# Value sums and maxima at later steps, values without the key-mask product, output rows leaving one iteration later

## The chip, the cores and the metric

One core of a Trainium2 chip runs the kernel. The metric is the device time of one execution in microseconds; the median of the runs before is 420.64 (420.29 to 420.75).

## What is computed

Cross attention with 16 heads over 8 batches of 512 rows and 256 columns, then a residual and a normalisation of each row:

```python
Q = relu(queries @ Wq.T + bq)      # queries = x
K = relu(keys @ Wk.T + bk)         # keys = values = ctx
V = relu(values @ Wv.T + bv)
scores = einsum('bhqd,bhkd->bhqk', Qh, Kh) / sqrt(dh)
key_mask = sign(abs(keys.sum(-1)))
scores = where(key_mask == 0.0, NEG, scores)     # then causal, NEG above the diagonal
attn = softmax(scores) * query_mask
out = einsum('bhqk,bhkd->bhqd', attn, Vh) + queries
return gamma * (out - mean) / (std + EPS) + beta
```

## The kernel before

The kernel computes the scores twice. For the first time in rows of queries (scores, L916), for VectorE's maxima of each row (step_max, L720); the second time transposed (scores_t, L936), with the maxima as an added row of the product's operand, so that ScalarE's exponential can write probabilities straight away (exponentials, L557) and TensorE can multiply them with the values (products, L976). Both are split in 20 steps of a batch. The transposed steps run 16 steps behind (LAG), so a batch's transposed step 0 runs at its own step 16, and step 10 at step 6 of the next iteration.

The outer loop is for t in range(B + 1) with 20 steps each, and every engine has it in its own program, in order; semaphores join them. "Iteration t" below is one such pass and starts with scores(t, 0) on TensorE. After the scores of a step, TensorE does at most one side job, by the table SIDE (L50): V 0 to 3, K 0 and 1, Q 0 and 1 are projections of the next batch (b = t + 1), KM transposes the row of masked keys, O transposes outputs, M transposes the row maxima, VS multiplies the sum of the values with ones. All side jobs share the PSUM tile ps_side, so each waits until the one before has been read (held, L873). The projections K and Q are made of high and low parts of their inputs; in_high comes from ScalarE (input_high, L584, at steps 3 and 8, IN_STEPS), in_low from GpSimd (input_low, L442), and side waits for all four pieces of in_low (L892).

GpSimd does, in the order written out at L520 to L545: low("Q", t, 1), residual(t - 2, 3), input_low("K"), addend(t - 1), residual(t - 1, 0), input_low("Q"), residual(t - 1, 1), low("K", b, 0), low("Q", b, 0), value_sum(b), residual(t - 1, 2), low("K", b, 1), values(b), leave(t - 2). value_sum adds the bias to v_raw, clips it at zero and adds up the four row tiles; values multiplies with the key mask into v_op, the operand of the products; leave multiplies a batch's y by gamma, adds beta and issues the DMA to the output. The residual with i = 3 is what VectorE's statistics (normalise, steps 0 and 1, at L792) wait for, at step 3 (NORM, L59).

The DMA queue on SP is in order too (L367 to L388): it copies the maxima rows (stack_maxima, L340) ahead of later parts of the operands. The transposed steps 0 and 10 wait for these rows (max_in, L939). In iteration 0 ScalarE also fills rows of the stacks (fix_rows, eight calls, FIX_STEPS), and reads V into v_raw (evacuate, L596).

## Time and profile before

| | us |
|---|---|
| median of three runs | 420.64 |
| the profiled execution's own time | 424.02 |
| its span | 422.1 |
| TensorE busy | 367.4 (87%) |
| VectorE busy | 315.4 (75%) |
| ScalarE busy | 290.5 (69%) |
| GpSimd busy | 287.1 (68%) |

The mean granted clock of TensorE over the profiled execution is 0.939 of full speed; most of what lacks lies in the first 57 us. PE is TensorE's matmuls, PEld its weight loads, DVE is VectorE, ACT ScalarE, POOL GpSimd, SPq a DMA issued on SyncE's queue. Iterations 1 to 7 start at 67.56, 110.55, 154.26, 199.84, 245.39, 292.02 and 337.57 us in this trace. A share of busy time says little here: each engine's idle time depends on who waits for whom, and that is read by iteration.

### The profile page before, as it was taken

The page shows a single profiled execution, that of the slowest core. Times are in us where ns is not written, and L with a number is a line of the kernel's source. Part 1 is how long each engine was busy: PE and PEld are TensorE (multiplying, and loading weights), DVE is VectorE, ACT ScalarE, POOL GpSimd, SP SyncE. Part 2 cuts the span into 40 slices and gives each one's busy share as a digit, 9 for nine tenths or more (in the row PEclk, how much of TensorE's full clock was granted, in tenths as well). Part 3 has the DMA queues.
Part 4 walks back from the last instruction along what each step waited for, and adds up shares of the span by engine and source line. Part 5 has one row for each costly group of instructions (what it writes and reads, how often), then busy time and mean ns, then how long its engine had stood idle before and what let it go on. Part 6 is the DMA issues. An engine that isn't in the chain of part 4 may idle for free.

```text
span 422.1 us, 10177 instructions
## 1 busy us (share of the span) xinstructions
PE 367.4 (87%) x3860; PEld 221.3 (52%) x3860; DVE 315.4 (75%) x636; ACT 290.5 (69%) x374; POOL 287.1 (68%) x431
## 2 busy tenths in 40 slices
PE   8668599999999999899989998999989987887850
PEld 7345366656565655556555565566555544443420
DVE  4545477676789886988698877877698859887836
ACT  5278948777777776778767875777777864577641
POOL 6785358666857598839984898659983995105860
PEclk9955689999999999999999998999999997999995
DMA  5685045233522345133514253233513232000111
GB/s 187 139 220 156 0 155 179 79 100 130 177 79 86 121 137 171 51 114 115 181 54 128 82 179 126 72 134 128 180 50 104 68 126 68 2 2 5 51 50 51
DMA packets 28768, 44.70 MB, mean 106 GB/s; under 512 B 4496, under 2 KB 11280, under 8 KB 28720
## 3 DMA queue, kind: packets, MB, share of 16 engines
q1 hardware_dynamic: 26096, 39.07, 28.7%
q0 software_dynamic: 1328, 3.81, 3.2%
q10 hardware_dynamic: 1296, 1.18, 1.0%
q8 instruction: 30, 0.49, 0.5%
q14 instruction: 18, 0.15, 0.1%
HBM read 13.76 MB, written 4.19 MB: 43 GB/s over the span
## 4 chain that ended last, share of the span: by engine, by line
PE 34%; POOL 24%; DVE 19%; ACT 11%; issue 8%; SPq 2%; DMA 1%; POOLq 0%; DVEq 0%; ACTq 0%
DVE block_max L725 9%; PE ps_o L988 8%; PE ps_s L933 6%; PE ps_side L895 5%; PE ps_t L957 4%; POOL v_raw L458 4%; ACT probs L565 4%; POOL y L506 3%; POOL y L503 3%; POOL v_raw L455 3%; PE ps_side L878 3%; POOL v_op L472 3%; ACT stack_Q L639 2%; PE ps_s L965 2%; PE ps_side L912 2%
## 5 line engine op out<-in xcount | busy, mean ns | idle before, releaser
L725 DVE TENSOR_REDUCE block_max<-ps_s 128x8 f32<-128x1024 f32 x160 | 194.4, 1219 | 49.1 <-PE ps_s L965 47.7
L565 ACT ACTIVATE probs<-ps_t 128x1024 f32<-128x1024 f32 x150 | 153.4, 1023 | 75.0 <-PE ps_t L965 73.7
L988 PE MATMUL ps_o<-probs,v_op 128*32 128x512 f32 (+3 forms) x1024 | 89.7, 445 | 5.5 <-ACT probs L565 5.5
L933 PE MATMUL ps_s<-stack_K,stack_Q 53*128 53x384 f32 (+3 forms) x512 | 85.3, 393 | 8.3 <-DMA stack_Q<-parts_q 5.4
L933 PEld LDWEIGHTS ps_s<-stack_K,stack_Q 53*128 53x128 f32 x512 | 43.9, 199 | 67.4 <-issue 53.7
L957 PE MATMUL ps_t<-stack_Q,stack_K 55*128 55x384 f32 (+2 forms) x480 | 66.3, 334 | 7.0 <-ACT probs L565 6.9
L496 POOL TENSOR_TENSOR acc<-acc,base 128x256 f32<-128x256 f32 x31 | 22.7, 731 | 42.1 <-DVE acc L768 41.0
L957 PEld LDWEIGHTS ps_t<-stack_Q,stack_K 55*128 55x128 f32 x480 | 41.1, 189 | 14.9 <-ACT probs L565 13.3
L965 PE MATMUL ps_s<-triangle,select 64*128 64x128 bf16 (+1 forms) x680 | 47.4, 219 | 0.0
L439 POOL TENSOR_TENSOR parts_q<-proj_q,parts_q 128x256 fp32r<-128x256 f32 x30 | 21.2, 729 | 26.4 <-ACT parts_q L594 26.3
L965 PE MATMUL ps_t<-triangle,select 64*128 64x128 bf16 (+1 forms) x600 | 38.6, 207 | 0.0
L988 PEld LDWEIGHTS ps_o<-probs,v_op 128*32 128x32 f32 x1024 | 23.5, 108 | 26.7 <-issue 16.6
L878 PE MATMUL ps_side<-wv_sb,ctxT_sb 128*128 128x257 f32 x112 | 35.4, 443 | 1.2 <-ACT v_sum L620 0.9
L965 PEld LDWEIGHTS ps_s<-triangle,select 64*128 64x128 bf16 x680 | 20.8, 100 | 18.6 <-issue 13.0
L458 POOL TENSOR_SCALAR v_raw<-v_raw 128x256 f32<-128x256 f32 x32 | 28.0, 900 | 3.3 <-DVE no_key L718 2.7
L447 POOL TENSOR_TENSOR in_low_K<-ctxT_sb,in_high_K 128x256 fp32r<-128x256 f32 x28 | 19.5, 724 | 8.7 <-ACT in_high_K L586 8.7
L439 POOL TENSOR_TENSOR parts_k<-proj_k,parts_k 128x256 fp32r<-128x256 f32 x28 | 20.0, 735 | 6.5 <-ACT parts_k L594 6.5
L447 POOL TENSOR_TENSOR in_low_Q<-xT_sb,in_high_Q 128x256 fp32r<-128x256 f32 x28 | 19.7, 735 | 6.6 <-ACT in_high_Q L586 6.5
L878 PEld LDWEIGHTS ps_side<-wv_sb,ctxT_sb 128*128 128x128 f32 x112 | 21.0, 208 | 6.1 <-ACT v_sum L620 1.1
L490 POOL TENSOR_TENSOR base<-base,x_sb 128x256 f32<-128x256 f32 x32 | 22.5, 732 | 0.6
L572 ACT ACTIVATE oT<-ps_o,least_denom 128x512 f32<-128x512 f32 x32 | 21.8, 682 | 1.4 <-PE ps_o L988 1.4
L792 DVE BATCH_NORM_STATS2 stats<-acc 128x6 f32<-128x256 f32 x32 | 11.8, 415 | 14.6 <-POOL acc L496 14.5
(135 smaller groups left out, 613.5 us busy)
## 6 DMA issues: line engine op xcount, KB each, us to landing
stack_K<-parts_k SPq DMA_DIRECT2D x96, 128.0 KB, 2.8
stack_Q<-parts_q SPq DMA_DIRECT2D x92, 128.0 KB, 2.7
ctxT_sb<-in_ctxT SPq DMA_DIRECT2D x8, 512.0 KB, 3.5
xT_sb<-in_xT SPq DMA_DIRECT2D x8, 512.0 KB, 4.2
x_sb<-in_x SPq DMA_DIRECT2D x8, 512.0 KB, 3.5
out<-y POOLq DMA_DIRECT2D x7, 512.0 KB, 4.9
stack_Q<-parts_q ACTq DMA_DIRECT2D x4, 128.0 KB, 5.1
stack_K<-no_key_row SPq DMA_DIRECT2D x32, 8.0 KB
```

Of the source, the lines that this page charges most:

```text
L439: g.tensor_tensor(parts[o][:, 1, c], proj[o][:, c], parts[o][:, 0, c].bitcast(F32), ALU.subtract)\
L447: g.tensor_tensor(low_of[o][:, c, h], in_sb[o][:, c, h], high_of[o][:, c, h].bitcast(F32), ALU.subtract)\
L458: steps.add(g.tensor_scalar(v_raw[:, q, 0:D], v_raw[:, q, 0:D], 0.0, None, ALU.max))
L490: g.tensor_tensor(base[:, q, :], base[:, q, :], x_sb[b % 2][:, q, :], ALU.add).then_inc(base_ready, 1)
L496: g.tensor_tensor(acc[b % 2][:, :, cols], acc[b % 2][:, :, cols], base[:, :, cols], ALU.add)\
L565: nc.scalar.activation(probs[:, slot:slot + 2, :], t_banks(b, j)[:], ACT.Exp, scale=SCALE).then_inc(p_ready, 1)
L725: v.tensor_reduce(dst, ps_s[n % 2][:].rearrange("p b (c k) -> p b c k", k=P), AX.X, ALU.max)\
L878: last = mm(bank[:, 0:D + 1], ctxT_sb[:, c, i * P:(i + 1) * P], wv_sb[:, c, :], start=(c == 0), stop=(c == KC - 1))
L933: mm(banks[:, s, c:c + w], q_s[rows, pair, tile * P:(tile + 1) * P], k_s[rows, pair, 0:w], start=(k == 0), stop=False, skip_group_check=True)
L957: mm(banks[:, s, c:c + w], k_s[rows, pair, tile * P:(tile + 1) * P], q_s[rows, pair, S - w:S], start=(k == 0), stop=False, skip_group_chec ...
L965: last = mm(diagonals(banks[:, s, :], columns, e), select[rows, e, :], triangle[rows, side, :].unsqueeze(1).to_broadcast([SUB, len(columns ...
L988: last = mm(ps_o[r * VC:(r + 1) * VC, S - w:S], v_op[b % 2][:, tile, 4 * group + r, :], probs[:, slot, c:c + w], start=(tile == 0), stop=( ...
```

## The change

- The table SIDE puts M 1 at step 3 instead of 1, M 0 at 13 instead of 11, VS at 18 instead of 6. The last pass (t = B) has a table of its own.
- values(b) no longer multiplies by the key mask: it writes max(v_raw, 0) into v_op, and the column of ones is set once at the start (blank_values). The key mask and its operation on VectorE go. Masked keys are still taken out of the scores by the added row.
- add_bias(b) is a function of its own and stays where value_sum stood; values(b) comes ahead of low("K", b, 1), value_sum(b) behind it, and it adds up pieces of v_op.
- leave comes one iteration later, behind input_low("K"): leave(t - 3) for t >= 3.
- At the start the order on GpSimd is low("Q", 0, 1), blank_values(0), values(0), value_sum(0).
- ScalarE's reading of V 0 waits for v_op_ready and mask_ready, and no longer for v_sum_ready.

```diff
--- before.py
+++ after.py
@@ -47,8 +47,10 @@
 
 
 
-SIDE = {0: ("O", 3), 1: ("M", 1), 2: ("V", 0), 4: ("V", 1), 5: ("O", 0), 6: ("VS", 0), 7: ("V", 2), 9: ("K", 0),
-        10: ("O", 1), 11: ("M", 0), 12: ("Q", 0), 14: ("V", 3), 15: ("O", 2), 16: ("KM", 0), 17: ("K", 1), 19: ("Q", 1)}
+SIDE = {0: ("O", 3), 2: ("V", 0), 3: ("M", 1), 4: ("V", 1), 5: ("O", 0), 7: ("V", 2), 9: ("K", 0), 10: ("O", 1),
+        12: ("Q", 0), 13: ("M", 0), 14: ("V", 3), 15: ("O", 2), 16: ("KM", 0), 17: ("K", 1), 18: ("VS", 0), 19: ("Q", 1)}
+
+SIDE_END = {0: ("O", 3), 1: ("M", 1), 5: ("O", 0), 10: ("O", 1), 15: ("O", 2), 18: ("O", 3)}
 BACK = {("O", 0): 1, ("O", 1): 1, ("O", 2): 1, ("O", 3): 2, ("M", 1): 1}
 FIX_STEPS = {5: ("K", 1, 0), 7: ("Q", 1, 0), 8: ("K", 1, 1), 9: ("Q", 1, 1)}
 LAST_STEP = 18
@@ -163,7 +165,6 @@
         parts = {"K": sb("parts_k", [P, PARTS, S], F32R), "Q": sb("parts_q", [P, PARTS, S], F32R)}
         stack = {o: [sb(f"stack_{o}{i}", [P, PAIRS, S], F32R) for i in range(2)] for o in "KQ"}
         v_raw = sb("v_raw", [P, NT, D + 1], F32)
-        key_mask = sb("key_mask", [P, NT], F32)
         no_key = sb("no_key", [P, NT], BF16)
         no_key_row = sb("no_key_row", [1, S], F32)
         v_sum_in = sb("v_sum_in", [P, 2, D], F32)
@@ -255,7 +256,7 @@
         N_CONST = 7
         N_W = 2 * 16
         N_BLANK = 5
-        LOW, V_OP = 2, NT + 1
+        LOW, V_OP = 2, NT
         WARM = 14
         FIRST_BANK = {("K", 0): ps_side[:], ("Q", 0): ps_o[:], ("K", 1): ps_t[:, 0, :], ("Q", 1): ps_t[:, 1, :],
                       ("V", 0): ps_s[0][:, 0, :], ("V", 1): ps_s[0][:, 1, :], ("V", 2): ps_s[1][:, 0, :],
@@ -269,7 +270,7 @@
 
             if (t, m) == (B, LAST_STEP):
                 return ("O", GROUPS - 1), B - 1
-            job = SIDE.get(m)
+            job = (SIDE if t < B else SIDE_END).get(m)
             b = batch_of(job, t) if job else -1
             return (job, b) if 0 <= b < B else (None, b)
 
@@ -448,33 +449,35 @@
                             .then_inc(in_low[o], 1)
 
             def value_sum(b):
-                pool.wait_ge(read["V"], nth("V", b, NT - 1))
-                pool.wait_ge(mask_ready, 2 * (b + 1))
-                if b >= 1:
-                    for q in range(NT):
-                        steps.add(g.tensor_tensor(v_raw[:, q, 0:D], v_raw[:, q, 0:D], bv_sb[:, 0:D], ALU.add))
-                    steps.wait()
-                for q in range(NT):
-                    steps.add(g.tensor_scalar(v_raw[:, q, 0:D], v_raw[:, q, 0:D], 0.0, None, ALU.max))
-                steps.wait()
+                clipped = v_op[b % 2][:, :, :, 0:DH]
+                pool.wait_ge(v_op_ready, V_OP * (b + 1))
                 if b >= 1:
                     pool.wait_ge(made["VS"], nth("VS", b - 1))
                 for q in range(2):
-                    steps.add(g.tensor_tensor(v_sum_in[:, q, :], v_raw[:, q, 0:D], v_raw[:, 2 + q, 0:D], ALU.add))
+                    steps.add(g.tensor_tensor(v_sum_in[:, q, :].rearrange("p (h d) -> p h d", d=DH), clipped[:, q],
+                                              clipped[:, 2 + q], ALU.add))
                 steps.wait()
                 g.tensor_tensor(v_sum_in[:, 0, :], v_sum_in[:, 0, :], v_sum_in[:, 1, :], ALU.add)\
                     .then_inc(v_sum_ready, 1)
 
+            def add_bias(b):
+                pool.wait_ge(read["V"], nth("V", b, NT - 1))
+                pool.wait_ge(mask_ready, b + 1)
+                for q in range(NT):
+                    steps.add(g.tensor_tensor(v_raw[:, q, 0:D], v_raw[:, q, 0:D], bv_sb[:, 0:D], ALU.add))
+
             def values(b):
+
                 if b >= 2:
                     pool.wait_ge(pv_done, (b - 1) * GROUPS * PV_STEPS)
                 for q in range(NT):
-                    g.tensor_tensor(v_op[b % 2][:, q, :, 0:DH], v_raw[:, q, 0:D].rearrange("p (h d) -> p h d", d=DH),
-                                    key_mask[:, q:q + 1].unsqueeze(2).to_broadcast([P, H, DH]), ALU.mult)\
-                        .then_inc(v_op_ready, 1)
-                g.tensor_copy(v_op[b % 2][:, :, :, DH:DH + 1],
-                              key_mask[:].unsqueeze(2).unsqueeze(3).to_broadcast([P, NT, H, 1])
-                              ).then_inc(v_op_ready, 1)
+                    g.tensor_scalar(v_op[b % 2][:, q, :, 0:DH], v_raw[:, q, 0:D].rearrange("p (h d) -> p h d", d=DH),
+                                    0.0, None, ALU.max).then_inc(v_op_ready, 1)
+
+            def blank_values(i):
+
+                steps.done(g.memset(v_op[i][:], 0.0))
+                steps.done(g.memset(v_op[i][:, :, :, DH:DH + 1], 1.0))
 
             def addend(b):
 
@@ -507,16 +510,17 @@
                 pool.wait_ge(y_scaled, (b + 1) * NT)
                 pool.dma_start(out[b].rearrange("(n p) d -> p n d", p=P), y[:]).then_inc(out_done, 16)
 
+            low("Q", 0, 1)
+            blank_values(0)
+            pool.wait_ge(read["V"], NT)
+            values(0)
             value_sum(0)
-            steps.done(g.memset(v_op[0][:], 0.0))
-            low("Q", 0, 1)
-            values(0)
             max_ones(pool, 1)
             for o in "KQ":
                 pool.wait_ge(w_high_ready, 1 if o == "K" else 2)
                 g.tensor_tensor(w_low[o][:], w_sb[o][:], w_high[o][:].bitcast(F32), ALU.subtract)\
                     .then_inc(w_low_ready, 1)
-            steps.done(g.memset(v_op[1][:], 0.0))
+            blank_values(1)
             for t in range(B):
                 b = t + 1
                 if t >= 1:
@@ -525,6 +529,8 @@
                     residual(t - 2, 3)
                 if b < B:
                     input_low("K", b)
+                if t >= 3:
+                    leave(t - 3)
                 if t >= 1:
                     addend(t - 1)
                     residual(t - 1, 0)
@@ -535,14 +541,14 @@
                 if b < B:
                     low("K", b, 0)
                     low("Q", b, 0)
-                    value_sum(b)
+                    add_bias(b)
                 if t >= 1:
                     residual(t - 1, 2)
                 if b < B:
+                    steps.wait()
+                    values(b)
                     low("K", b, 1)
-                    values(b)
-                if 2 <= t < B - 1:
-                    leave(t - 2)
+                    value_sum(b)
             residual(B - 2, 3)
             leave(B - 3)
             addend(B - 1)
@@ -601,9 +607,8 @@
                 act.wait_ge(made[kind], nth(kind, b, i))
                 if kind == "V":
                     if i == 0:
-                        act.wait_ge(mask_ready, 2 * b)
+                        act.wait_ge(mask_ready, b)
                         act.wait_ge(v_op_ready, V_OP * b)
-                        act.wait_ge(v_sum_ready, b)
                     nc.scalar.activation(v_raw[:, i, :], ps_side[:, 0:D + 1], ACT.Copy).then_inc(read[kind], 1)
                 elif kind == "M":
                     if b >= 1:
@@ -712,9 +717,7 @@
             def key_masks(b):
                 dve.wait_ge(read["V"], nth("V", b, NT - 1))
                 if b >= 1:
-                    dve.wait_ge(v_op_ready, V_OP * b)
                     dve.wait_ge(made["KM"], nth("KM", b - 1))
-                v.tensor_scalar(key_mask[:], v_raw[:, :, D], 0.0, None, ALU.not_equal).then_inc(mask_ready, 1)
                 v.tensor_scalar(no_key[:], v_raw[:, :, D], 0.0, NO_KEY, ALU.is_equal, ALU.mult).then_inc(mask_ready, 1)
 
             def step_max(b, m):
@@ -895,7 +898,7 @@
                                 last = mm(bank, w[kind][:, c, cols], a[kind][:, c, :], start=(c == 0 and k == 0),
                                           stop=(c == KC - 1 and k == 2))
                 elif kind == "KM":
-                    pe.wait_ge(mask_ready, 2 * (b + 1))
+                    pe.wait_ge(mask_ready, b + 1)
                     for n_tile in range(NT):
                         last = mm(bank[0:1, n_tile * P:(n_tile + 1) * P], no_key[:, n_tile:n_tile + 1], ident_b[:],
                                   start=True, stop=True)
```

## Rows read from the trace of the kernel before

**Rows 1.** Iterations 2, 3, 5: length, busy of PE, PEld, DVE, ACT, POOL; clock; DMA.
```profile
110.55:154.26 43.71, 42.83 (x482) 26.05 (x481) 37.80 (x77) 33.64 (x46) 29.72 (x46) 1.00 0.33 112
154.26:199.84 45.58, 42.81 (x482) 25.98 (x481) 37.77 (x77) 33.91 (x47) 36.03 (x55) 1.00 0.37 118
...
245.39:292.02 46.63, 44.64 (x481) 26.92 (x480) 36.74 (x77) 33.79 (x47) 36.05 (x55) 0.96 0.36 117
```

**Rows 2.** Chain that ended last, around step 0 of iteration 4: start, us, what.
```profile
204.94 2.78 POOL y L506 x4
...
210.29 0.70 POOL acc L496
```

**Rows 3.** Timeline of TensorE, iteration 4: start, us, what, [idle before it, and who ended it].
```profile
182.72 0.50 PE L895 MATMUL ps_side<-in_high_Q,w_high_Q 128*128 128x512 f32 x1
...
199.84 0.50 PE L933 MATMUL ps_s<-stack_K,stack_Q 53*128 53x512 f32 x2
...
212.94 0.51 PE L933 MATMUL ps_s<-stack_K,stack_Q 53*128 53x384 f32 x4 [0.33 <-DVE block_max L725]
215.56 0.70 PE L904 MATMUL ps_side<-v_sum_in,ones 128*128 128x256 f32 x2 [1.06 <-DVE acc L768]
...
227.22 0.30 PE L907 MATMUL ps_side<-ident,max_parts 128*64 128x128 f32 x1 [0.73 <-DVE acc L768]
```

**Rows 4.** Timeline of GpSimd, iteration 4.
```profile
202.07 2.79 POOL L503 TENSOR_TENSOR y<-y,gamma_sb 128x256 f32<-128x256 f32 x4
...
208.88 1.41 POOL L439 TENSOR_TENSOR parts_q<-proj_q,parts_q 128x256 fp32r<-128x256 f32 x2
...
210.94 2.78 POOL L447 TENSOR_TENSOR in_low_K<-ctxT_sb,in_high_K 128x256 fp32r<-128x256 f32 x4
215.13 0.24 POOL L482 TENSOR_SCALAR uniform<-factor 128x4 f32<-128x4 f32 x1 [1.41 <-DVE factor L765]
...
221.49 2.81 POOL L447 TENSOR_TENSOR in_low_Q<-xT_sb,in_high_Q 128x256 fp32r<-128x256 f32 x4
```

**Rows 5.** Timeline of ScalarE, iteration 4, step 3.
```profile
208.16 1.05 ACT L586 ACTIVATE in_high_K<-ctxT_sb 128x1024 fp32r<-128x1024 f32 x1
```

**Rows 6.** Timeline of GpSimd, start of iteration 2.
```profile
113.20 1.42 POOL L439 TENSOR_TENSOR parts_q<-proj_q,parts_q 128x256 fp32r<-128x256 f32 x2 [0.40 <-ACT parts_q L594]
```

**Rows 7.** Timeline, iteration 0: issues of the maxima rows, and their product.
```profile
55.79 1.39 SPq L343 DMA_DIRECT2D stack_Q<-max_rows  x2
...
59.23 0.44 PE L957 MATMUL ps_t<-stack_Q,stack_K 55*128 55x512 f32 x2
```

**Rows 8.** Start and iteration 0: line L458 (ns min/median/max), then timelines.
```profile
L458 POOL TENSOR_SCALAR v_raw<-v_raw x32: 834/850/2526, 15.1 to 332.3; 128x256 f32<-128x256 f32 x32
...
14.80 2.54 DVE L285 CAST stack_K<-fixed_k 4x2048 fp32r<-4x2048 f32 x2
...
25.40 1.41 POOL L439 TENSOR_TENSOR parts_q<-proj_q,parts_q 128x256 fp32r<-128x256 f32 x2 [1.53 <-ACT parts_q L594]
...
30.04 0.37 ACT L607 ACTIVATE v_raw<-ps_side 128x257 f32<-128x257 f32 x1
50.60 0.69 ACT L581 ACTIVATE proj_k<-ps_side,bk_sb 128x512 f32<-128x512 f32 x1
...
52.55 0.79 PE L895 MATMUL ps_side<-in_high_Q,w_high_Q 128*128 128x512 f32 x1
```

**Rows 9.** Timeline of TensorE, iteration 7: scores of steps 4, 9 and 14.
```profile
345.53 0.50 PE L933 MATMUL ps_s<-stack_K,stack_Q 53*128 53x256 f32 x4
...
359.75 0.79 PE L933 MATMUL ps_s<-stack_K,stack_Q 53*128 53x256 f32 x4
...
369.89 0.50 PE L933 MATMUL ps_s<-stack_K,stack_Q 53*128 53x256 f32 x4
```

**Rows 10.** Two-microsecond stretches at the gaps of iterations 4 and 5; as rows 1.
```profile
214.00:216.00 2.00, 0.94 (x10) 0.30 (x4) 1.93 (x5) 1.56 (x2) 0.78 (x2) 1.00 0.00 0
...
262.00:264.00 2.00, 2.00 (x15) 1.29 (x15) 1.97 (x6) 0.93 (x2) 1.92 (x4) 0.50 0.00 0
```

## The prediction

> **What bounds the kernel now.** I first read the busy times by iteration [rows 1]. An iteration is one pass of the outer loop over t: 20 steps of TensorE. Iteration 2 takes 43.7 us; iteration 3 takes 45.6 (4 and 6 the same), with the same 42.8 us of TensorE work. So something adds 1.9 us per iteration from t = 3 on, and it starts just when the first output leaves at the end of iteration 2. The chain that ended last says what [rows 2]: it runs over GpSimd's value work, then y (the leaving of a batch), then a residual, and only then to VectorE. The reader should see that the leaving is no side work: it stands ahead of the residual for which VectorE's statistics at step 3 wait. TensorE's own gaps in iteration 4 (199.84 to 245.39) are the other end of that [rows 3]: 0.33 us at step 6 and 1.06 before the value sum's product, both behind VectorE, and 0.73 at the product of the maxima. In iteration 2 the whole idle time is 43.7 - 42.8 = 0.9 us [rows 1]; so 43.3 us is about what a full iteration costs if only the wait for the maxima (some 0.4 there) goes.
>
> **Where the leaving goes.** leave(t - 3) now stands behind input_low("K") and ahead of addend, residual(t - 1, 0) and input_low("Q"). The product Q of step 12 waits for all of input_low("Q"). GpSimd works in order, so I add the queue up from its own rows of iteration 4, in times from step 0 of the iteration:
> - input_high("K") on ScalarE ends at 208.16 + 1.05 = 209.2, 9.4 after step 0 [rows 3, 5]. The product of the maxima no longer stands ahead (0.25 us, and 0.2 of wait by the difference of steps): 8.9.
> - input_low("K"): from 210.94, 2.75. leave with the issue of its DMA: 202.07 to 208.88, 6.8. addend and residual(t - 1, 0): 215.13 to 221.49, 6.4. input_low("Q"): 2.8 [rows 4]. The sum is 18.75.
> - So Q can start 27.7 us after step 0. Before, it was ready at 224.3, 24.5 after step 0, and TensorE came at 182.72 + 45.55 = 228.27, at 28.4 [rows 3, 4]; the 1.4 us for which GpSimd waited for the factors are used up now.
> - TensorE without its gaps would be at Q after 28.4 - 0.33 - 1.06 - 0.73 - 0.2 (gaps), - 0.9 (maxima and values sum, now behind Q), about 24.9 to 25.2 us.
> So TensorE meets a new gap of 2.5 to 2.8 us ahead of Q, in iterations 3 to 6 (b = t + 1 has to be below 8). From Q to the next step 0 it takes 199.84 - 182.72 = 17.1 us [rows 3], plus 0.25 for the maxima and 0.65 for the value sum, which moved there: 18.0. An iteration is 27.7 + 18.0 = 45.7 us where it was 45.55. The queue of GpSimd stays the bound; only its closing edge moves, from the statistics to Q. For four iterations: +0.4 us (bounds -0.8 and +1.6, if each term of the queue is 0.1 off).
>
> **The values.** The product with the key mask (four of 0.62 us and a copy of 0.30) goes; the maximum writes v_op directly. These 2.5 us were on the old chain. On the new one they are not: between Q of one iteration and input_high("K") of the next, GpSimd is no longer late (without leave, at the start of iteration 2, its low("Q", b, 1) waits 0.40 us for ScalarE [rows 6]), so they become idle time of GpSimd. I cost them at nothing; the new gap at Q covers them. The step of the sum moves, with its four operations, behind low("K", b, 1), and its product from 6 to 18: both have over ten steps before addend reads them: nothing. ScalarE's values 0 now waits for v_op_ready only, far ahead in all iterations but the first.
>
> **The maxima.** Their product at 3 and 13 in place of 1 and 11 leaves three steps to the transposed scores that need the row (6 and 16), where there were five. At 3: the product ends 7.7 after step 0, ScalarE first finishes the exponentials and input_high (8.6), copies until 8.9; SP issues two DMAs of 0.66 each [rows 7], so the second starts at 9.6. How long it takes to land isn't shown. From above it is bounded by iteration 0: the two issues begin at 55.79, the second about 56.5, and the product that needs them starts at 59.23 without a wait for them [rows 7], so at most 2.7. That gives 12.3, against about 12.6 at which TensorE arrives: no gap, with 0.3 us in hand. At 13, behind the new gap, the slack is larger. I take 0 per iteration; the bounds are 0 and 0.8. In exchange no product of maxima stands right behind O 1 at step 11, where it waited for VectorE's reading of O (0.73 us in iteration 4 [rows 3], some 0.4 in iteration 2): -0.4 for iteration 2.
>
> **Iteration 0.** ScalarE's copy of V 0 (30.04) now waits for values(0), which comes behind low("Q", 0, 1) and both memsets: 25.40 + 1.4 + 1.8 + 0.3, and four maxima of 0.83 [rows 8], ends at 32.4. ScalarE's eight fix_rows follow it one behind the other, so K is read 1.2 us later than at 50.60 + 0.69 [rows 8] (the value sum's copy, 0.4, no longer stands there, and V 1 waits 1.5). But Q at 52.55 stood behind the product of the maxima, which is gone: both come to 52.5. Then come the maxima, 0.3, the product V 3 held by their copy, 0.1, the wait for the row of maxima at step 16, 0.4 (0 to 0.9), and the value sum's product at 18, 0.6: +1.4 us (0.4 to 3).
> The four first maxima are a place where two readings differ. In the trace one of them took 2526 ns, the others about 834 [rows 8], and it ran beside VectorE's copy from 14.80. I take 834, as nothing but maxima from PSUM runs on VectorE at 29 us.
> The Trainium skill (SBUF — State Buffer, "SBUF: two separate sides") says that VectorE in a two-port mode and GpSimd lock each other out for a whole instruction, which fits this row; if it were a first use of the code instead, iteration 0 would be 1.7 us longer.
>
> **Iteration 7** has no projections, so no new gap, and leave(4) runs in GpSimd's idle time. Step 4 starts at 345.53, step 9 at 359.75: 14.2 us, where the next five steps take 10.1 [rows 9]. The 4.1 us are two waits of 0.80 and 1.07 behind the late residual, and 2.2 for a stretch at half clock. All of it goes: -4.1.
>
> **The clock.** TensorE's granted clock fell to 0.50 (1.2 GHz) twice in the steady part: at about 262 after the gaps of 0.35 and 1.07 in iteration 5, and at about 353 to 360 after those of iteration 7 (the first is in [rows 10]). Iterations 3, 4 and 6 had gaps as large and no fall (iteration 4: [rows 10]). The fall cost iteration 5 1.1 us, against its neighbours [rows 1]. The new gap is one piece of 2.5 us or more, four times, and TensorE has Q's six matmuls and full steps right behind it. I take it that it brings a fall each time, at 1.1 to 1.65 us (half of the 3.3 us at half clock in iteration 5): 1.35 each, +5.4.
> The Trainium skill (TensorE: Matmul & The Clock Gate, "What's actually happening") has the clock fall only after a window idle throughout. The falls after gaps of 1.07 us with work around them speak against this here.
>
> **The sum**, against the profiled execution's own time, 424.0 (span 422.1 and 1.9 around it): +1.4 (t = 0), -0.4 (t = 2), +0.4 (t = 3 to 6), -1.1 (the old fall in t = 5), -4.1 (t = 7), +5.4 (new falls) = 425.6. The median, 420.6, is 3.4 lower than that execution; its two falls of the clock are worth 1.1 + 2.2 = 3.3, so the timed runs probably had none. Counted from the median: +1.4 - 0.4 + 0.4 - 1.9 + 5.4 = 425.5. I forecast 425.5.
>
> **Rivals.**
> A (chance 0.56): as summed, most of the four new gaps with a fall of the clock: 425.5, by itself 423 to 427.5.
> B (0.22): the clock stays up. Place: the new gap ahead of Q in t = 3 to 6; price 5.4 less: 420.1, by bounds 418.5 to 421.8. For it: three of four gaps of 1.4 us in sum brought no fall. Against: the new one is twice that and in one piece. It decides as soon as fewer than one in four falls. Same 0.14, faster 0.08. This is also what the skill's rule on idle windows would give.
> C (0.06): the leaving is hidden and the iterations run at TensorE's pace. Place: GpSimd between input_high("K") and Q; it decides if the queue there is shorter than 16 us instead of 18.75. Then t = 3 to 6 take 43.3 each: 4 x 2.3 = 9.1 less than before, and 420.6 + 1.4 - 0.4 - 9.1 - 1.9 = 410.6. Against it stand all rows of the queue.
> D (0.08): the row of maxima lands late, 0.8 us in some 13 places, half of it hidden by the gap: A plus 4 to 6, 430.
> E (0.08): falls in one or two iterations: 422 to 423.
>
> What this kernel's measurement can tell from no change is about 0.2%, 0.8 us: 419.8 to 421.5. Slower: A, D and E, 0.72; same 0.14; faster B's low part and C, 0.14. The range 419.0 to 428.5 leaves out C, most of D and little of B.
>
> **What would show it.** In the profile after: GpSimd's in_low_Q ending 27.7 us after step 0 in t = 3 to 6, and a gap of TensorE of 2.5 to 2.8 us ahead of L895's Q, released by GpSimd's in_low_Q; no wait of VectorE's statistics for the residual; clock 0.50 for some 3 us behind each gap; iteration 7 some 10 us per five steps throughout; iteration 0 some 1.4 us longer. A gap at Q under 1 us, or DMA stack_Q<-max_rows as a releaser, would prove the queue's or the maxima's sum wrong.

## The result and the profile after

The changed kernel takes 429.50 us (427.03 to 431.95) where the kernel before takes 420.69 (420.29 to 424.16) beside it: a ratio of 1.019 (1.011 to 1.027). A second measurement of the same kernel, with 11 runs of before beside it, gives 1.018 (1.014 to 1.023), so the change costs about 8 us. The ratios are made of fast executions alone, which matters mainly in experiment 1, where two of its twelve were in a slower state. The profiled execution is 429.94 with a span of 427.2 and a mean granted clock of 0.948, against 424.02, 422.1 and 0.939 before: there the difference is 5.9 us, and it is taken apart below.

The page's busy times, the row of the granted clock in 40 slices, and the shares of the chain that ended last, after:

```profile
PE 369.4 (86%) x3860; PEld 222.7 (52%) x3860; DVE 319.6 (75%) x628; ACT 291.5 (68%) x374; POOL 267.9 (63%) x393
...
PEclk9969589999999999999998999989998999999995
...
PE 47%; POOL 19%; ACT 14%; issue 12%; DVE 4%; SPq 2%; DMA 2%; ACTq 0%; POOLq 0%; DVEq 0%
```

GpSimd has 38 instructions and 19 us of work less than before, and the kernel is slower: that work was not the limit. VectorE's share of the chain is 4% (19% before), and in the steady part the clock shows 8 tenths in three slices of 10.7 us, one in each of iterations 4, 5 and 6.

Iterations 1 to 6 after, as [rows 1]:

```profile
69.62:113.16 43.54, 42.70 (x478) 25.75 (x478) 30.59 (x49) 32.06 (x42) 26.75 (x40) 1.00 0.35 118
113.16:157.39 44.23, 43.39 (x482) 26.24 (x481) 37.52 (x76) 33.86 (x46) 27.49 (x41) 1.00 0.33 111
157.39:203.57 46.18, 43.38 (x482) 26.25 (x481) 38.64 (x76) 33.89 (x47) 33.82 (x50) 1.00 0.37 117
203.57:251.23 47.66, 44.90 (x482) 27.18 (x481) 38.70 (x76) 33.89 (x47) 33.76 (x50) 0.96 0.36 114
251.23:298.88 47.65, 44.89 (x481) 27.16 (x480) 38.69 (x76) 33.88 (x47) 33.76 (x50) 0.96 0.36 114
298.88:346.53 47.65, 44.89 (x481) 27.09 (x481) 38.66 (x76) 33.88 (x47) 33.74 (x50) 0.96 0.32 102
```

Three levels stand in it. Without leave an iteration takes 44.23 (t = 2), with leave 46.18 (t = 3), and with a clock of 0.96 on top 47.65 (t = 4 to 6). Before, t = 2 took 43.71 [rows 1]: even without leave, 0.5 us were added. Iteration by iteration, after minus before, from the starts (those of before stand in the section on its time and profile, those of after in the rows above):

| | t=0 | t=1 | t=2 | t=3 | t=4 | t=5 | t=6 | t=7 and end | outside the span | sum |
|---|---|---|---|---|---|---|---|---|---|---|
| us | +2.1 | +0.5 | +0.5 | +0.6 | +2.1 | +1.0 | +2.1 | -3.9 | +0.8 | +5.9 |

The new queue of GpSimd in iteration 3 (step 0 at 157.39), from the chain that ended last:

```profile
166.68 2.80 POOL in_low_K L448 x4
169.48 2.77 POOL y L506 x4
...
172.31 2.81 POOL y L509 x4
...
176.67 2.34 POOL base L488 x4
...
179.08 2.81 POOL base L493 x4
...
183.40 2.10 POOL in_low_Q L448 x3
```

and TensorE at Q behind it, in iteration 3, with TensorE's waits over the whole span (us in total, times, longest):

```profile
185.63 0.47 PE L898 MATMUL ps_side<-in_high_Q,w_high_Q 128*128 128x512 f32 x1 [1.95 <-POOL in_low_Q L448]
```
```profile
PE ps_side L898 <- POOL in_low_Q L448: 7.7, 4, 2.0
...
PE ps_side L898 <- POOL in_low_K L448: 4.8, 1, 4.8
...
PE ps_side L898 <- ACT proj_k L587: 2.2, 1, 2.2
```

The queue starts 9.29 after step 0 and ends at 185.50, so 18.8 later; TensorE starts Q 28.24 after step 0. What comes behind the gap is the second part. Two-microsecond stretches at the gap of iteration 4, then at the gap of iteration 3, columns as [rows 1]:

```profile
230.00:232.00 2.00, 0.21 (x1) 0.24 (x2) 1.97 (x4) 0.93 (x1) 2.00 (x4) 1.00 1.07 322
232.00:234.00 2.00, 2.00 (x6) 1.15 (x5) 1.01 (x2) 0.00 (x0) 1.71 (x3) 0.60 0.56 121
234.00:236.00 2.00, 2.00 (x21) 1.57 (x24) 0.31 (x1) 0.78 (x2) 0.00 (x0) 0.54 0.35 114
184.00:186.00 2.00, 0.37 (x2) 0.36 (x3) 1.97 (x4) 0.75 (x1) 2.00 (x4) 1.00 1.10 315
186.00:188.00 2.00, 2.00 (x20) 1.46 (x20) 0.86 (x2) 0.69 (x1) 1.58 (x3) 1.00 0.59 108
```

Behind the same gap the granted clock is at 0.60 and 0.54 in one iteration (mostly the lower level, 1.2 GHz: six matmuls in 2 us) and at 1.00 in the other (20 matmuls). I call the first a fall of the clock. It costs 47.65 - 46.18 = 1.47 us.

The third part is small and repeats in every iteration. With M and VS moved, steps 1, 6 and 11 have no side job. Step 12 of iteration 2 after (TensorE, then ScalarE), and the same place before:

```profile
138.19 0.50 PE L936 MATMUL ps_s<-stack_K,stack_Q 53*128 53x512 f32 x2
138.81 0.51 PE L960 MATMUL ps_t<-stack_Q,stack_K 55*128 55x512 f32 x2
```
```profile
137.73 1.02 ACT L571 ACTIVATE probs<-ps_t 128x1024 f32<-128x1024 f32 x1 [0.95 <-PE ps_t L968]
```
```profile
136.33 0.50 PE L933 MATMUL ps_s<-stack_K,stack_Q 53*128 53x512 f32 x2
136.67 0.40 PE L957 MATMUL ps_t<-stack_Q,stack_K 55*128 55x512 f32 x2
```

After, the transposed product starts 0.06 us after the exponential's end (137.73 + 1.02 = 138.75), 0.62 behind the scores; before, 0.34 behind them, with the exponential over for 0.47 (it ended at 136.20). A step without a side job ends earlier, and the next one waits for ScalarE to empty ps_t. Step 7 of iteration 2 after, behind the emptied step 6, shows the same: 0.62 behind the scores (0.33 before), 0.06 behind the end of ScalarE's exponential at 128.13. So does step 2 (0.62 against 0.38).

```profile
127.57 0.50 PE L936 MATMUL ps_s<-stack_K,stack_Q 53*128 53x512 f32 x2
128.19 0.50 PE L960 MATMUL ps_t<-stack_Q,stack_K 55*128 55x512 f32 x2
```

The three waits are 0.24, 0.29 and 0.28 longer than before, 0.8 us together. By the starts of the steps of iteration 2, steps 1, 6 and 11 are shorter by 0.25, 0.63 and 0.69, and steps 2, 3, 4, 7, 12, 13 and 18 longer by 0.09, 0.22, 0.15, 0.34, 0.40, 0.25 and 0.64: 2.09 - 1.57 = +0.52.

Iteration 0: ScalarE's copy of V 0, the first K of iteration 0 and the product that needs the row of maxima:

```profile
32.16 0.39 ACT L612 ACTIVATE v_raw<-ps_side 128x257 f32<-128x257 f32 x1 [2.17 <-POOL v_op L474]
```
```profile
43.25 0.76 PE L898 MATMUL ps_side<-in_high_K,w_high_K 128*128 128x512 f32 x1 [4.78 <-POOL in_low_K L448]
...
59.03 0.51 PE L960 MATMUL ps_t<-stack_Q,stack_K 55*128 55x512 f32 x2 [0.86 <-DMA stack_Q<-max_rows]
```

The +2.1 of iteration 0 is the figure of this one execution. Iteration 1 starts at 69.62 here; in four other profiled executions with the same program up to there it starts at 68.95 (experiment 12), 71.69, 71.91 and 71.82 (experiments 1, 2 and 4). In the last three the granted clock is 0.50 to 0.54 from 50 to 68 us, here 0.75 and 0.79. Why it differs isn't shown.

### The profile page after: what moved, and what is told of

The parts are those of the page before. It is cut to its first block, busy times and chain, and to the rows that moved or that the text cites. A ratio compares the mean times of both kernels' runs of the same rounds, so it can differ in the third digit from the quotient of the medians.

```text
span 427.2 us, 10130 instructions
## 1 busy us (share of the span) xinstructions
PE 369.4 (86%) x3860; PEld 222.7 (52%) x3860; DVE 319.6 (75%) x628; ACT 291.5 (68%) x374; POOL 267.9 (63%) x393
## 4 chain that ended last, share of the span: by engine, by line
PE 47%; POOL 19%; ACT 14%; issue 12%; DVE 4%; SPq 2%; DMA 2%; ACTq 0%; POOLq 0%; DVEq 0%
PE ps_o L991 10%; PE ps_side L898 10%; PE ps_s L936 7%; PE ps_t L960 7%; ACT probs L571 6%; PE ps_side L881 3%; PE ps_side L915 3%; POOL y L509 3%; POOL base L493 3%; POOL in_low_K L448 3%; POOL y L506 3%; POOL in_low_Q L448 3%; PE ps_s L968 2%; ACT stack_Q L644 2%; POOL base L488 2%
## 5 line engine op out<-in xcount | busy, mean ns | idle before, releaser
L936 PE MATMUL ps_s<-stack_K,stack_Q 53*128 53x384 f32 (+3 forms) x512 | 83.7, 386 | 8.7 <-DMA stack_Q<-parts_q 5.2
L960 PE MATMUL ps_t<-stack_Q,stack_K 55*128 55x384 f32 (+2 forms) x480 | 68.0, 341 | 9.1 <-ACT probs L571 5.5
L936 PEld LDWEIGHTS ps_s<-stack_K,stack_Q 53*128 53x128 f32 x512 | 43.0, 195 | 57.2 <-issue 42.1
L881 PE MATMUL ps_side<-wv_sb,ctxT_sb 128*128 128x257 f32 x112 | 32.8, 416 | 1.9 <-ACT v_raw L612 1.4
L474 POOL TENSOR_SCALAR v_op<-v_raw 128x256 f32<-128x256 f32 x32 | 26.4, 852 | 0.2
L467 POOL TENSOR_TENSOR v_raw<-v_raw,bv_sb 128x256 f32<-128x256 f32 x28 | 18.2, 684 | 7.5 <-DVE no_key L721 7.5
L881 PEld LDWEIGHTS ps_side<-wv_sb,ctxT_sb 128*128 128x128 f32 x112 | 19.5, 194 | 6.3 <-ACT v_raw L612 1.7
L766 DVE RECIPROCAL recip<-ps_side 128x16 f32<-128x16 f32 x32 | 8.2, 256 | 19.0 <-PE ps_side L915 19.0
```

The lines of the kernel that those rows point to most:

```text
L474: g.tensor_scalar(v_op[b % 2][:, q, :, 0:DH], v_raw[:, q, 0:D].rearrange("p (h d) -> p h d", d=DH), 0.0, None, ALU.max).then_inc(v_op_read ...
L881: last = mm(bank[:, 0:D + 1], ctxT_sb[:, c, i * P:(i + 1) * P], wv_sb[:, c, :], start=(c == 0), stop=(c == KC - 1))
L936: mm(banks[:, s, c:c + w], q_s[rows, pair, tile * P:(tile + 1) * P], k_s[rows, pair, 0:w], start=(k == 0), stop=False, skip_group_check=True)
L960: mm(banks[:, s, c:c + w], k_s[rows, pair, tile * P:(tile + 1) * P], q_s[rows, pair, S - w:S], start=(k == 0), stop=False, skip_group_chec ...
```

## The experiments

Ratios are to the kernel before, measured beside each; its median was 421.88 us for the first four kernels, 421.21 for the next four and 421.29 for the last four. Three questions were open: how much is the move of leave and how much the clock behind it, what the new places of the side jobs and of the values do by themselves, and what the new start costs. "Lengths" are iterations 3 to 6. In 1 and 9, leave_gamma is the four products of leave and leave_beta its additions and the DMA.

**1. leave in two parts, apart from each other** (on the changed kernel; all else as changed):

```diff
+                if t >= 3:
+                    leave_gamma(t - 3)
                 if b < B:
                     input_low("K", b)
-                if t >= 3:
-                    leave(t - 3)
 ...
                     low("K", b, 0)
+                if t >= 3:
+                    leave_beta(t - 3)
+                if b < B:
                     low("Q", b, 0)
```

> The changed kernel with leave cut in two on GpSimd: the four products with gamma go ahead of input_low(K), where GpSimd stands idle for 4.5 us in iteration 4, the four additions of beta and the DMA go between low(K, b, 0) and low(Q, b, 0), where it stands idle for 2.4 to 3.9 us. Theory Q (leave in GpSimd's queue between input_low(K) and input_low(Q) makes the gap of 1.95 us ahead of Q, and the gap makes the clock fall): no gap ahead of Q, no clock at 0.50 in iterations 3 to 6, each of them 44.2 to 44.6 us as iteration 2 is (44.23) where they took 46.2 and 47.65; 429.5 - 1.8 - 3 x 3.3 = about 417.8. Theory S (the later steps of sums and maxima cost it, leave doesn't): iterations stay above 46 us and the time above 426.

Measured: 426.67 us over all twelve executions, ratio 1.009 (1.005 to 1.013). A miss. The gap at Q is gone as expected, but the lengths are 45.93, 45.87, 45.96 and 46.75 (the last with a fall), with another gap in its place. TensorE at step 15 of iteration 4, and ScalarE at step 14 of iteration 3:

```profile
240.73 0.66 PE L924 MATMUL ps_side<-ident,oT 128*128 128x128 f32 x4 [1.51 <-ACT v_raw L621]
```
```profile
193.89 0.60 ACT L641 ACTIVATE y<-acc,shift,rstd 128x256 f32<-128x256 f32 x1 [2.46 <-DMA out<-y]
```

The output's DMA, issued at 190.29, now ends after ScalarE wants to write the next y into the same tile; ScalarE waits 2.46 us for it, and its copy of ps_side, behind that in order, is late. The half of leave that I had moved to a free place had a deadline that the queue of GpSimd doesn't show.

**2. leave back at the end of the iteration** (changed kernel, everything else kept):

```diff
-                if t >= 3:
-                    leave(t - 3)
 ...
                     value_sum(b)
+                if 2 <= t < B - 1:
+                    leave(t - 2)
```

> The changed kernel with leave(t - 2) back at the end of the iteration, all else as changed. Theory Q: no gap ahead of Q; instead VectorE's statistics at step 3 wait for the residual again, by less than before (2.66 us), since 2.5 us of the value work are gone: iterations 3 to 6 about 44.9 us, 429.5 - 1.3 - 3 x 2.75 + 1 (iteration 7) = about 421. Theory S: as the changed kernel, 427 to 430.

Measured: 420.78, ratio 0.9965 (0.9942 to 0.9988); lengths 44.43, 44.41, 44.43, 44.42, clock 1.00. So within the changed kernel the move of leave alone costs some 9 us, and the rest together gains 1. That the time came out at the 421 expected is in part luck: the iterations take 44.4 instead of 44.9, and iteration 1 starts at 71.91 instead of 69.62.

**3. The move of leave alone, on the kernel before:**

```diff
                 if b < B:
                     input_low("K", b)
+                if t >= 3:
+                    leave(t - 3)
 ...
-                if 2 <= t < B - 1:
-                    leave(t - 2)
```

> The kernel before with one part of the change, leave(t - 3) behind input_low(K). Theory Q: a gap of 2 us or a little more ahead of Q in iterations 3 to 6, released by GpSimd's in_low_Q; iterations of 28.3 + 17.1 = 45.5 us without a fall of the clock, 47 with one; iteration 7 some 4 us shorter than in the profiled execution of before; 420.7 - 1.9 + 3 x 1.5 = about 423, and 419 without falls. Theory S: leave isn't what costs, so no gap and below 417.

Measured: 422.64, ratio 1.001 (0.998 to 1.004). Lengths 46.96, 46.91, 45.43, 46.93, that is, one without a fall of the clock at 45.43 and three with one. The gap at Q is 1.23 and the product of the maxima ahead of it waits 0.87. So on the kernel before the same move costs nothing that can be told from noise (422.64 against 421.88): it trades iterations of 45.55 for 45.43, or 46.9 with a fall. The 9 us of experiment 2 are against a kernel in which leave at its old place had become cheaper (44.4).

**4. The gap filled** (changed kernel): eight more matmuls into the bank that Q overwrites anyway, ahead of the wait for in_low. They add work, the results are the same.

```diff
+                        if kind == "Q" and i == 0 and b >= 4:
+                            pe.wait_ge(in_high["Q"], b)
+                            for _ in range(8):
+                                mm(bank, w_high["Q"][:, 0, cols], high_of["Q"][:, 0, :], start=True, stop=True)
                         if i == 0:
                             pe.wait_ge(in_low[kind], b * 2 * KC)
```

> The changed kernel with eight more matmuls of 512 columns (0.23 us each, 1.9 us in all) ahead of the wait for in_low_Q, in iterations 3 to 6: they write the bank that Q then overwrites. More work for TensorE, no transfer and no order changed, the wait as long. Theory C (the idle gap makes the clock fall, and each fall costs 1.5 us): clock 1.00 throughout iterations 3 to 6, each 46.2 us, 429.5 - 3 x 1.47 = about 425, in spite of the added work. Theory W (the time lost in iterations 4 to 6 is the queue's, and the low clock costs nothing beside it): 47.65 us each as before, 429 to 430.

Measured: 425.01, ratio 1.006 (1.003 to 1.009). Iteration 4, as [rows 1]:

```profile
205.86:252.01 46.15, 45.31 (x490) 27.62 (x490) 38.62 (x75) 33.85 (x46) 33.80 (x50) 1.00 0.38 119
```

(The row begins 0.05 behind the iteration's start.) All four lengths are 46.14 to 46.20 at a clock of 1.00: the queue's wait stays, the falls are gone. This separates the two parts: eight useless matmuls gain 4.5 us against the changed kernel's 429.5, by the ratios some 5, which is three to four falls of 1.5.

**5. The old table SIDE in the changed kernel** (M at 1 and 11, VS at 6):

```diff
-SIDE = {0: ("O", 3), 2: ("V", 0), 3: ("M", 1), ... 13: ("M", 0), ... 18: ("VS", 0), 19: ("Q", 1)}
+SIDE = {0: ("O", 3), 1: ("M", 1), 2: ("V", 0), ... 6: ("VS", 0), ... 11: ("M", 0), ... 19: ("Q", 1)}
```

> The changed kernel with the table of side jobs of before: the maxima's products at steps 1 and 11, the value sum's at 6; values, leaving and start as changed. Theory M (the moved side jobs cost 0.5 us per iteration, since the next big job after an output product now waits for VectorE's reading instead of the small one, and since V 1 waits for the copy of the maxima): iteration 1 about 43.0, iteration 2 about 43.7, iterations 3 to 6 with a gap ahead of Q of 1.2 us as in the run with the leaving alone, 45.4 to 45.5 without a fall of the clock and 46.9 with one; about 4 us less than the changed kernel, 425. Theory N (the places of the side jobs cost nothing, leaving and start make it all): 429 as changed, iterations 46.2 and 47.65.

Measured: 425.11, ratio 1.006 (1.002 to 1.009). Iterations 1, 2 and 3:

```profile
68.81:111.77 42.96, 42.37 (x477) 25.69 (x476) 30.61 (x49) 31.85 (x42) 26.78 (x40) 1.00 0.37 120
111.77:155.49 43.72, 42.82 (x481) 26.10 (x480) 37.68 (x76) 33.63 (x46) 27.48 (x41) 1.00 0.33 112
155.49:200.96 45.47, 42.85 (x481) 26.08 (x481) 38.97 (x76) 33.79 (x47) 33.74 (x50) 1.00 0.37 120
```

Iterations 1 and 2 are back at before's 42.99 and 43.71. So the 0.5 us per iteration belong to the table alone. Its gap at Q is 1.23 to 1.25, behind a wait of 0.87 to 0.88 at the product of the maxima, and two of four iterations had a fall (46.92, 46.93). The table as changed costs 4.4 us of 429.5, 0.5 to 0.7 in each of six iterations. In iterations 3 to 6 the 0.7 have another cause than in 1 and 2: Q starts 28.4 after step 0 here and 28.2 in the changed kernel, but from Q to the next step 0 it is 17.1 here and 17.9 there, as the maxima and the value sum stand behind the gap and no longer ahead of it. Whether the longer gap also brings more falls, the times don't say: the profiled execution has two falls and a clock of 0.939, while the eight executions near 425 have 0.928 to 0.932 and so probably had more.

**6. The old order at the start** (changed kernel): low("Q", 0, 1) behind value_sum(0).

```diff
-            low("Q", 0, 1)
             blank_values(0)
             pool.wait_ge(read["V"], NT)
             values(0)
             value_sum(0)
+            low("Q", 0, 1)
```

> The changed kernel with the start's order on GpSimd undone: blank_values(0), values(0) and value_sum(0) ahead of low(Q, 0, 1), as value_sum(0) was before. Theory I (ScalarE's copy of V 0 and GpSimd's in_low_K, both late by this order, cost iteration 0 its time, 2.1 us in the changed kernel's profile and 4.2 in three of the experiments'): no gap of 4.8 us ahead of K in iteration 0, iteration 1 starts at 68 to 69 us instead of 69.6 to 71.9; 2 to 4 us less than the changed kernel, 426 to 427.5. Theory J (iteration 0 is bound by ScalarE's eight fix_rows either way, what was lost is the value sum's and the maxima's place): start of iteration 1 at 69.5 or later, the time as changed.

Measured: 427.84, ratio 1.016 (1.012 to 1.019); iteration 1 starts at 68.59 instead of 69.62, the rest is the same as in the changed kernel, three falls of four included. By these medians the new start costs 1 to 2 us, but that isn't clear of noise: the interval overlaps that of the changed kernel (1.014 to 1.023), which in experiment 12 starts iteration 1 at 68.95.

**7. The values' part alone:** the edits of 2, 5 and 6 together in the changed kernel, so that what is left of the change is add_bias, values and value_sum behind low("K", b, 1).

```diff
# 2, 5 and 6 together
                     low("K", b, 1)
                     value_sum(b)
+                if 2 <= t < B - 1:
+                    leave(t - 2)
```

> The values part alone: no key mask product, v_op written by the maximum, value_sum behind low(K, b, 1); side jobs and leaving where the kernel before has them, start as in the run before this one. Theory Q with M and I: this part alone is good: 2.5 us less in the chain value work, leave, residual, statistics, so iterations 3 to 6 take 43.7 to 44.2 us (before 45.55), iteration 1 43.0, iteration 2 43.7, start of iteration 1 at about 67.5; 4 x 1.6 + 1 = 7 to 8 us less than before, about 414. Rival: the value sum's late step makes a wait of its own (its product at 6 waits, or the residual does), and it is 418 or more.

Measured: 422.36, ratio 1.001 (0.997 to 1.004); lengths 45.28, 45.21, 45.26, 45.23. A miss by 8 us: I had taken the 2.5 us saved per iteration off the old chain. TensorE at step 6 of iteration 3:

```profile
168.06 0.70 PE L907 MATMUL ps_side<-v_sum_in,ones 128*128 128x256 f32 x2 [1.08 <-DVE acc L771]
```

This wait is [rows 3]'s, as long as before. value_sum moved behind low("K", b, 1), where it stands ahead of leave on GpSimd; it put back on the chain what the key mask had taken off. What was saved ahead of low("K", b, 1) became a wait there, for ScalarE's reading of K:

```profile
150.94 1.43 POOL L440 TENSOR_TENSOR parts_k<-proj_k,parts_k 128x256 fp32r<-128x256 f32 x2 [2.17 <-ACT parts_k L600]
```

Experiment 2 is this kernel with the new table (and the new start): there the lengths are 44.4, and the waits at steps 6 and 11 (1.08 and 0.74 here) are gone. So with leave at the end of the iteration the new table gains 0.8 us per iteration, where behind input_low("K") it costs 0.7.

**8. The new table SIDE alone, in the kernel before:**

```diff
-            job = SIDE.get(m)
+            job = (SIDE if t < B else SIDE_END).get(m)
# and SIDE, SIDE_END as in the change
```

> The kernel before with the changed table of side jobs alone. Theory M: iterations 1 and 2 0.5 us longer (43.5 and 44.2), 3 to 6 still bound by the leaving and the statistics, 45.6 to 45.9, iteration 0 0.6 us longer for the value sum's product: 421.9 + 2.5 = about 424 at most, 422.5 at least. Theory N: no difference from before, 421.5 to 422.3, iteration 2 at 43.3.

Measured: 438.57, ratio 1.043 (1.038 to 1.048), far worse than expected; lengths 49.24, 49.01, 47.88, 47.86. GpSimd at the end of iteration 2, VectorE's statistics, and TensorE at step 6:

```profile
154.50 1.23 POOL L465 TENSOR_TENSOR v_sum_in<-v_raw 128x256 f32<-128x256 f32 x2 [2.71 <-PE ps_side L906]
```
```profile
170.02 0.75 DVE L794 BATCH_NORM_STATS2 stats<-acc 128x6 f32<-128x256 f32 x2 [4.89 <-POOL acc L498]
```
```profile
171.96 0.50 PE L935 MATMUL ps_s<-stack_K,stack_Q 53*128 53x384 f32 x4 [2.18 <-DVE block_max L727]
```

value_sum at its old place must wait until TensorE has used the sum before, and that product is now at step 18. GpSimd stands still for 2.7 us, with residual, leave and the next iteration's queue behind it. So the new table needs the new place of value_sum. The reverse doesn't hold: the values' part with the old table costs nothing (experiment 7), and the fastest kernel here has it (experiment 10).

**9. leave around input_low("K")**, with the old start order: gamma ahead, beta and the DMA behind.

```diff
+                if t >= 3:
+                    leave_gamma(t - 3)
                 if b < B:
                     input_low("K", b)
                 if t >= 3:
-                    leave(t - 3)
+                    leave_beta(t - 3)
```

> The changed kernel with its start's order undone and leave cut in two around input_low(K): gamma in GpSimd's idle 4.5 us ahead of it, beta and the DMA (3.7 us) behind it, so the queue to Q is 18.95 - 2.8 = 16.1 us and Q is ready 25.4 us after step 0, before TensorE comes at 26.3; the DMA is issued at 16 us, 15 ahead of ScalarE's next writes to y at step 14, on which the first splitting failed. Theory Q: no gap ahead of Q and none at O 2, no fall of the clock, iterations 2 to 6 all 44.2 us; start of iteration 7 at 68.6 + 43.55 + 5 x 44.2 = 333.2, end 80.7 later, 414 us of span, 416 in time. If the steps' places were the cause alone (theory S): 426 or more.

Measured: 416.77, ratio 0.988 (0.984 to 0.992). The lengths are 44.23 or 44.24, the length of its iteration 2 (44.24): the leaving is hidden. GpSimd waits for in_high_K anyway ahead of input_low (4.52 us in iteration 4 of the changed kernel, below), and half of leave fits there.

```profile
212.86 2.80 POOL L448 TENSOR_TENSOR in_low_K<-ctxT_sb,in_high_K 128x256 fp32r<-128x256 f32 x4 [4.52 <-ACT in_high_K L592]
```

**10. As 9, with the old table SIDE** (the edit of 5):

```diff
# 9, and SIDE with M at 1 and 11, VS at 6
```

> The run before this one, with the old table of side jobs. Theory M (the new places cost 0.5 us per iteration): iterations 43.0, 43.7 and, since the residual and the statistics are no longer late, 43.7 for 3 to 6 too; iteration 1 starts at 66 as in the run of the values alone; 66 + 43 + 5 x 43.7 + 81 = 408.5 of span, 410.5 in time. Rival: with the old table the value sum's product at 6 stands behind O 0 again and waits there for VectorE (1.07 us in the values run), 44.5 each and 414 or more.

Measured: 410.06 (409.20 to 411.35), ratio 0.973 (0.969 to 0.976): 2.7% faster than before, and the fastest here. Lengths 43.55 or 43.56; iteration 3 of it, then of kernel 9:

```profile
153.79:197.35 43.56, 42.90 (x481) 26.16 (x480) 37.40 (x76) 33.70 (x47) 33.77 (x50) 1.00 0.38 124
```
```profile
156.32:200.55 44.23, 43.39 (x482) 26.24 (x481) 36.90 (x76) 33.89 (x47) 33.79 (x50) 1.00 0.37 122
```

**11. As 9, with only the value sum late** (M at 1 and 11, VS at 18):

```diff
-        3: ("M", 1), ... 13: ("M", 0),
+        1: ("M", 1), ... 11: ("M", 0),
```

> As the two runs before, with the maxima at 1 and 11 (old) and the value sum at 18 (new): tells which of the moved jobs costs. By theory M a big job right behind a step that ends with O waits 0.35 us for VectorE; with the maxima back only V 2 at step 7 does: iteration 1 at 43.3, iterations 2 to 6 at 44.05; 413 in time. If it is the value sum's place that costs all: 43.5 and 44.2 as with the new table.

Measured: 413.45, ratio 0.981 (0.977 to 0.984), lengths 43.99 to 44.05. Of the 0.67 us between 9 and 10, the value sum's step alone is about 0.5 and the maxima's 0.2. The expectations of 5, 7, 10 and 11 put this on VectorE's reading of O. The rows at steps 7 and 12 above don't bear that out: there the transposed product starts on the exponential's end. By steps, this kernel against 10 is 0.63 shorter at the emptied step 6, 0.35 longer at step 7 behind it, 0.63 longer at 18, and 0.14 longer at 11 and 12 together.

**12. The changed kernel again:**

```diff
# no edit
```

> The changed kernel itself, unchanged, once more on another chip, for more profiled looks at the clock: a gap of 1.9 to 2.0 us ahead of Q in iterations 3 to 6, a fall of the clock in three or four of them at 1.5 us each, start of iteration 1 at 69.6 to 71.9, ratio to before 1.016 to 1.022. Were the gap innocent of the falls, they would come elsewhere or in fewer than half of the iterations.

Measured: 429.31, ratio 1.018 (1.015 to 1.022), lengths 47.62, 47.63, 47.62, 47.64, a clock of 0.96 in all four.

## Why the prediction came out as it did

The sign, the gap at Q and the falls behind it held (A, 425.5 with chance 0.56). The time, 429.5, lies 4 us above the forecast and 1 above the range. The step that failed is that the side jobs could be moved at no cost. By its steps:

- **The queue to Q: right in its length, its start too early.** 18.8 us from its start instead of 18.75, Q 28.2 after step 0 instead of 27.7, and 17.9 from Q to the next step 0 instead of 18.0. The base of an iteration is 46.18 instead of 45.7; what lacks is nearly all in the start of the queue (9.29 instead of 8.9). So the four iterations cost +0.6 each, +2.4, where I had +0.4 with bounds up to +1.6. Emptying step 1 was to bring the end of input_high("K") forward by 0.45, from 9.37 to 8.9; it ends at 9.21, because step 2 then waits for ScalarE: the step that failed, again.
- **The gap at Q: right in place, too long.** 1.9 instead of 2.5 to 2.8, as TensorE arrives at 26.3 and not at 25. That is the next point, not a saving.
- **The side jobs, taken at nothing and -0.4: wrong, the step that failed.** I asked only whether a moved product would find its input and its reader in time, and saw no row for what a step without a side job does to the next one. Each iteration without leave pays +0.5 (experiments 5 and 10 give it back), so t = 1 and t = 2 are +1.1 together where I had -0.4. What the runs show in its place: a step behind an emptied one waits for ScalarE's exponential, 0.2 to 0.3 us each in steps 2, 7 and 12 of iteration 2. (Step 4 is 0.15 longer as well; what holds it isn't shown.) In iterations 3 to 6 what this costs behind the start of the queue hides in the gap at Q and makes it shorter; the maxima and the value sum behind Q I had counted (18.0).
- **The falls of the clock: right.** I took four at 1.35 us, +5.4. One costs 1.47; three came in the profiled execution and four in experiment 12, so 4.4 and 5.9. Experiment 4 shows them by taking them away. The page of the Trainium skill that I weighed (TensorE: Matmul & The Clock Gate, "What's actually happening") has the clock fall after an idle window, which I had read as a window idle throughout. By that reading it was rival B, 420.1; the clock fell in 10 of 12 iterations with this gap (below), so the reading didn't hold here.
- **Iteration 0: +2.1 instead of +1.4,** inside its bounds (0.4 to 3); in experiment 12 it is +1.4, in experiments 1, 2 and 4 it is +4.1 to +4.4, outside them. The row of maxima was late by 0.86 instead of 0.4. K waited 4.78 for in_low_K, and Q 2.2 for ScalarE's reading of K (4.7 before, by the product of the maxima that stood there). The first four maxima took 835 to 863 ns each, as I had taken them. Back beside VectorE's copy (experiment 7) one took 2731:

```profile
L474 POOL TENSOR_SCALAR v_op<-v_raw x32: 835/850/2731, 14.8 to 328.9; 128x256 f32<-128x256 f32 x32
```
```profile
14.73 2.54 DVE L286 CAST stack_K<-fixed_k 4x2048 fp32r<-4x2048 f32 x2
```

  So it is not a first use of the code, which both kernels have. The Trainium skill (SBUF — State Buffer, "SBUF: two separate sides") has VectorE in a two-port mode and GpSimd lock each other out for a whole instruction. The 2731 ns beside the 2.54 us copy agree with it; which mode the copy runs in no row shows.
- **Iteration 7: right.** -3.9 with the end, against -4.1. VectorE's statistics no longer wait for the residual in iterations 3 to 7 (2.65 to 3.00 us before).
- **Outside the span** 0.8 us came that I had not counted (2.7 against 1.9). The changed kernel's other executions have 1.7 to 2.6 there, so it is no property of the change; I have no cause for it.
- **The sum.** By profiled executions it is +1.6 predicted against +5.9 measured: iterations 1 and 2 +1.5 too little, iterations 3 to 6 +1.1 (+5.8 measured, +4.7 counted), iteration 0 +0.7, outside +0.8, iteration 7 +0.2. By medians the change costs 8.8, since before's profiled execution lies 3.4 above its median, as I had allowed for, and after's only 0.4 above its own: before's timed runs can do without its two falls, while the changed kernel's clock is 0.927 to 0.948 in all ten runs of the two measurements. An estimate from the lengths above against a before without falls: +1.4 (t = 0, as in experiment 12), +1.1 (t = 1 and 2), +2.4 (base of t = 3 to 6), +5.9 (four falls), -1.9 (t = 7) = +8.9. Against the forecast's +4.9 the largest parts are t = 1 and 2 (1.5) and the base of t = 3 to 6 (2.0, of which 1.2 come from the late input_high), not the falls (0.5).
- **Rival C (the leaving is hidden, 410.6)** was refused rightly for this place, but experiment 9 shows how near it was: the same work, half of it moved ahead of input_low("K") into GpSimd's wait, and with the old table 410.1.
- **Rival D (maxima late in 13 places)** fell: the DMA of the row holds TensorE once, in iteration 0.

## What to carry to other kernels

Before moving a step on an engine that works in order, write down its deadline on both sides: who waits for what stands behind it, and who wants its buffers back. In the changed kernel the same leave costs 9 us behind input_low("K") against its old place, 1.5 us of gap elsewhere through the output's DMA, and nothing with half of it in the wait just ahead; in the kernel before, the move behind input_low("K") costs nothing measurable, because the old place was as dear. A part of a change is therefore to be measured in both kernels. Taking a small job out of a step gains less than the job if the next step then waits for another engine, and it costs in full where it is put down behind the gap that bounds the iteration. A gap of TensorE is to be priced with the clock behind it.

## What the hardware showed that I had not expected

- After a gap of TensorE of 1.9 to 1.95 us at Q (after, experiments 6 and 12) 10 of 12 iterations had a fall, each for 1.5 us; with 1.23 to 1.25 and another 0.87 to 0.88 some 2 us ahead of it (experiments 3 and 5) 5 of 8; with 2.14 to 2.18 at step 6 (experiment 8) 4 of 4; at step 15 with 1.5 to 1.6 (experiment 1) 1 of 4; with the gap filled 0 of 4. The same gap at the same place sometimes does and sometimes doesn't.
- Such a fall adds 1.47 us to a gap of 1.9, and eight matmuls whose result nobody reads took it away at no cost to the queue (46.14 to 46.20 against 46.18).
- TensorE's busy time in iteration 2 rose from 42.83 [rows 1] to 43.39 with the same 482 matmuls: the wait for ScalarE, 0.3 us in a step, isn't shown as idle time, and only the starts of the products give it.
